# Two of the three parts of the keys go to the key stack by transfers issued from ACT

## Chip, cores and metric

The kernel runs on one core of a Trainium2 chip. The metric is the device time of one execution in microseconds (us); lower is better.

## What is computed

The reference is a decoder of four layers over 16 sequences of 256 tokens of width 128, with a context of 64 tokens. Each of its 12 blocks adds its result to `x` after a layer norm. Five blocks are attention with 16 heads of 8 dimensions: `a0` (all keys), `a1` and `a3` (causal), and `a2` and `a4` (keys and values from the context). Cut to one of them:

```
q, k, v = heads(norm(x) @ Wq), heads(src @ Wk), heads(src @ Wv)
score = einsum("bhqd,bhkd->bhqk", q, k) * scale          # + bias or mask
x = x + (softmax(score) @ v).merged @ Wo
```

The other blocks are two cross attentions, one attention over 38 fixed offsets, and four feed-forward blocks, most of them with routed experts.

## The kernel before

The unit of work is one block for one sequence, for example `("a1", 5)`; there are 192, and 80 of them are attention units (16 for each of `a0` to `a4`). Four streams (lanes) run side by side; unit n belongs to lane n modulo 4. A class `Plan` writes one order of steps for all lanes from a table of spans. Each engine (PE, ACT, DVE, POOL and SyncE, called SP) goes through its own share of these steps in that one order and waits on semaphores, so an instruction that waits holds up all later ones of its engine, those of other lanes too.

An attention unit has the steps `stats`, `norm`, `turn_norm`, `project`, `split`, `max`, `split_max`, `turn_max`, `core`, `back`, `turn`, `out`. The float32 queries and keys (`qk`, 512 columns of 128 partitions, 320 where the keys are the context) are written as a sum of three bfloat16 parts, in `split`:

- ACT (L1094, the helper `copy`) rounds `qk` to part 0 and signals `part0`;
- DVE (L1419) subtracts part 0 from `qk` into `res` and signals `res_ready`;
- ACT (L1094) rounds `res` to part 1 and signals `part1`;
- DVE (L1424) subtracts part 1 from `res` into part 2 and signals `parts_ready`.

The parts lie in `parts`, which the trace calls `work`. They have to be moved across partitions into two stacks, `q_stack` (`qs`) and `k_stack` (`ks`), where each head has 8 row groups, called slots: part 0 of the queries goes to three slots, part 1 to two, part 2 to one, and so it is with the keys, in other slots. Each move is one DMA. SP issues them all: after `part0` one of constant rows (L1909), three of q and three of k; after `part1` two of q and two of k; after `parts_ready` one of q and one of k (all at L1918): 13 for a unit. The first unit of each lane in each block has three more of constant rows (L1912, L1914). They increment `stack_ready[lane]`, and PE waits for the full count ahead of the first `max` matmul (L713 in a causal block, L730 in the others). SP also stores the maxima (`store_max`, L1934).

Behind the two copies of `split`, ACT goes on with other lanes: exponentials of `core` (L1131), which PE's value matmuls (L794, L804) read, and copies out of the accumulators (L1094). POOL works out 1/sqrt(variance) between the DVE steps `stats` and `norm`. ACT issues few DMAs: seven loads of a group of weights (L1240).

Of the kernel before, what the change touches and what calls it, by code (L numbers as in the profile page):

```python
# [11 lines left out]
SEQ = 256  # L12
# [66 lines left out]
for _g, _names in enumerate(LAYOUT):  # L79
# [3 lines left out]
    for _name, _cols in _names:  # L83
# [13 lines left out]
Q_SLOTS = {0: (2, 1, 3), 1: (1, 4, 2), 2: (0, 1, 1)}  # L97
K_SLOTS = {0: (0, 1, 3), 1: (3, 2, 2), 2: (4, 1, 1)}
# [6 lines left out]
ATT = {"a0": (SEQ, False, HD ** -0.5), "a1": (SEQ, True, P ** -0.5), "a2": (CTX, False, HD ** -0.5),  # L105
       "a3": (SEQ, True, None), "a4": (CTX, False, HD ** -0.5)}
# [57 lines left out]
def stream_of(s, b):  # L164

    return UNITS.index((s, b)) % STREAMS
# [173 lines left out]
def build_decoder(nc, x_in, context_in, mask_in, packed, packed_bf, rows_q, rows_k, rows_pb, image_q, image_k, image_kc, out,  # L340
                  units=UNITS):
    ctx = ExitStack()
    with ctx:
        def sb(name, shape, dt=F32):
            return ctx.enter_context(nc.sbuf_tensor(name, shape, dt))
# [34 lines left out]
        qs = sb("q_stack", [P, STREAMS, H // 2, SEQ], BF16)  # L380
        ks = sb("k_stack", [P, STREAMS, H // 2, SEQ], BF16)
# [25 lines left out]
        def both(at, *dims):  # L407

            n = int(np.prod(dims))
            v = work[:, 0:STREAMS * PART].rearrange("p (b n) -> p b n", b=STREAMS)[:, :, at:at + n]  # L410
            if len(dims) == 1:
                return v
            names = "xyz"[:len(dims)]
            return v.rearrange(f"p b ({' '.join(names)}) -> p b {' '.join(names)}", **dict(zip(names[1:], dims[1:])))
# [3 lines left out]
        parts = both(1024, 768).bitcast(BF16).rearrange("p b (c t) -> p b c t", c=3)  # L418
# [59 lines left out]
        def signal(name, keys, by=1):  # L478

            return Signal(sem(name), keys, by)  # L480

        def during(*names, only=None):

            return [tuple(key) for step, *key in plan.steps if step in names and (only is None or key[0] in only)]
# [23 lines left out]
        part0 = signal("part0", during("split"))  # L508
        res_ready = signal("res_ready", during("split"))
        part1 = signal("part1", during("split"))  # L510
# [3 lines left out]
        def on_lane(lane, step, *only):  # L514
            return [(s, b) for s, b in during(step, only=only or None) if stream_of(s, b) == lane]
# [3 lines left out]
        def first_of_lane(s, b):  # L519

            return firsts[stream_of(s, b)][s] == [(s, b)]

        stack_ready = [signal(f"stack_ready{n}", on_lane(n, "split"),
                              lambda s, b: 16 * (13 + 2 * first_of_lane(s, b))) for n in lanes]
# [63 lines left out]
        made_in = [(key[1], key[2] + 1 if step == "o_scores" else 0) for step, *key in plan.steps if step in ("o_project", "o_scores")]  # L588
        prod_ready = signal("prod_ready", [(b, 2 * i + n) for b, i in made_in if i < NSLOT // 2 for n in range(2)])
        prod_used = signal("prod_used", [(b, i) for _, b, i in during("o_scores")])  # L590
        osum_taken = signal("osum_taken", [(b, i) for _, b, i in during("o_scores")])
        L_ready = signal("L_ready", [(b, i) for _, b, i in during("o_scores")])
        ltok_ready = signal("ltok_ready", [(b, t, g) for _, b, t, g in during("o_turn")])
        lmax_ready = signal("lmax_ready", [(b, t) for _, b, t in during("o_max")])
# [491 lines left out]
        def _(act):  # L1086
# [6 lines left out]
            def copy(dst, src, done, **kw):  # L1093
                act.activation(dst, src, ACT.Copy, **kw).then_inc(done.s, 1)  # L1094
# [15 lines left out]
            def att_split(s, b):  # L1110
                lane = stream_of(s, b)
                n = SEQ + ATT[s][0]
                act.wait_ge(qk_ready.s, qk_ready.at(s, b))
                copy(parts[:, lane, 0, 0:n], qk[:, lane, 0:n], part0)
                act.wait_ge(res_ready.s, res_ready.at(s, b))
                copy(parts[:, lane, 1, 0:n], res[:, lane, 0:n], part1)

            def att_maxT(s, b):
                lane = stream_of(s, b)
                copy(negmT[0:3 * H, lane, :], see(banks, "maxT", s, b)[0:3 * H, 0:P].bitcast(BF16), negmT_ready)  # L1120
# [107 lines left out]
            def o_back(s, b, c):  # L1228
                lane = stream_of(s, b)
                n = min(2, 5 - 2 * c)  # L1230
                copy(PT[:, lane, 2 * c:2 * c + n, :].rearrange("p c t -> p (c t)"), see(banks, "oback", b, c)[:, 0:n * SEQ], PT_ready)

            emit = {"begin": begin, "turn_norm": norm, "split": att_split, "turn_max": att_maxT, "core": att_core, "turn": att_turn,
                    "cross_khat": cross_khat, "cross_scores": cross_scores, "cross_turn": cross_turn,
                    "cross_out": cross_out, "logits": ffn_logits, "chunk": ffn_chunk, "o_project": o_project, "o_scores": o_scores,
# [629 lines left out]
        def _(sp):  # L1865
            def after(sig, *key):
                sp.wait_ge(sig.s, sig.at(*key))
# [8 lines left out]
            for g in (8, 0):  # L1876
                a, n, to = GROUP[g]
# [20 lines left out]
            def slot_of(stack, lane, slot, n):  # L1898

                return stack[slot::8, lane, :, 0:n]  # L1900

            def split(s, b):

                lane, nk = stream_of(s, b), ATT[s][0]
                biased = int(s in ("a1", "a2"))
                for c, ready in ((0, part0), (1, part1), (2, parts_ready)):
                    after(ready, s, b)
                    if c == 0:
                        sp.dma_start(slot_of(qs, lane, 6, SEQ), rows_q[biased]).then_inc(stack_ready[lane].s, 16)  # L1909
                        if first_of_lane(s, b):  # L1910
                            keys = image_k[biased, 0, 0] if nk == SEQ else image_kc[0, 0, 0]
                            sp.dma_start(slot_of(ks, lane, 6, nk), keys).then_inc(constant_rows[lane].s, 16)  # L1912
                            for tile, n in ((qs, SEQ), (ks, nk)):
                                sp.dma_start(slot_of(tile, lane, 7, n), rows_q[0, :, 0:n]).then_inc(stack_ready[lane].s, 16)  # L1914
                    for tile, n, at, slots in ((qs, SEQ, 0, Q_SLOTS), (ks, nk, SEQ, K_SLOTS)):
                        first, step, count = slots[c]
                        for slot in range(first, first + step * count, step):
                            sp.dma_start(slot_of(tile, lane, slot, n),  # L1918
                                         parts[:, lane, c, at:at + n]).then_inc(stack_ready[lane].s, 16)
                if s == "a2":  # L1920
                    after(mask_ready, s, b)
                    if first_of_lane(s, b):
                        after(constant_rows[lane], s, b)
                    for odd in range(2):
                        sp.dma_start(ks[64 * odd + 6:64 * odd + 7, lane, :, 0:CTX],
                                     maskneg[0:H // 2, lane, :]).then_inc(mask_stored[lane].s, 16)
# [21 lines left out]
            sp.wait_ge(const_set, 15)  # L1948
            sp.wait_ge(images_set, 16 * 6)
            emit = {"split": split, "turn_max": store_max, "select": store}  # L1950
            for step, *key in plan.steps:
                if step in emit:
# [164 lines left out]
```

## Time and profile before

| | |
|---|---|
| median of 3 runs | 4171.18 us (4169.86 to 4171.28) |
| profiled execution | 4173.23 us, its span 4171.4 us |
| PE busy | 3472.2 us (83%) |
| DVE busy | 2871.5 us (69%) |
| ACT busy | 1567.4 us (38%) |
| mean granted TensorE clock | 0.918 of full speed |

The busy time of an engine doesn't contain its waits, and not the time in which it issues DMAs. The page's chain of work goes back from the last instruction to whatever released it; its shares say what the span passes through. SPq and ACTq are the instruction queues of SP and ACT, in which DMA issues are recorded.

### The profile page before, as it was taken

The numbers are of one execution on the slowest core, as the hardware profiler recorded it, in microseconds if no ns is written. First come the engines' busy times: TensorE is split into PE (matmuls) and PEld (weight loads), VectorE is DVE, ScalarE is ACT, GpSimd is POOL, SyncE is SP. The second block draws the span as 40 slices with busy tenths as digits, with TensorE's granted clock in tenths as the row PEclk, the third lists the DMA queues.
The fourth block names the chain that finished last, engine by engine and source line by source line (L and its number), as shares of the span: only waits on it lengthen the run. The fifth ranks groups of instructions, "written<-read, shape, count | busy, mean of one in ns | idle before, by whom it ended". The sixth has DMA issues, their size and how long they took to land.

```text
span 4171.4 us, 77110 instructions
## 1 busy us (share of the span) xinstructions
PE 3472.2 (83%) x27060; PEld 2580.5 (62%) x27060; DVE 2871.5 (69%) x8713; ACT 1567.4 (38%) x3422; POOL 836.3 (20%) x2836
## 2 busy tenths in 40 slices
PE   3666678888788789999999999976799998897667
PEld 1333467767444678888666666654688886454346
DVE  4776478888678456666888888856444445886566
ACT  1555554554355224444211111124433333453443
POOL 2111256676111220000001000011100000111123
PEclk8998579999899679999999999988899999998889
DMA  3111000000221000000010000011000001211110
GB/s 115 45 43 26 1 1 12 1 1 11 79 52 44 1 1 9 1 1 1 1 43 1 1 1 1 8 31 44 15 1 1 1 1 32 51 48 38 44 39 20
DMA packets 163957, 90.56 MB, mean 22 GB/s; under 512 B 48662, under 2 KB 160278, under 8 KB 162934
## 3 DMA queue, kind: packets, MB, share of 16 engines
q1 hardware_dynamic: 162570, 70.97, 6.9%
q10 hardware_dynamic: 1008, 14.65, 0.9%
q8 instruction: 223, 3.65, 0.4%
q14 instruction: 156, 1.28, 0.1%
HBM read 27.97 MB, written 2.30 MB: 7 GB/s over the span
## 4 chain that ended last, share of the span: by engine, by line
PE 49%; DVE 26%; issue 7%; POOL 6%; ACT 6%; SPq 4%; DMA 2%; DVEq 0%; ACTq 0%; POOLq 0%
PE banks L967 10%; PE banks L948 8%; PE banks L950 8%; SPq L1918 3%; DVE negm L1439 3%; PE banks L1064 3%; ACT work L1094 2%; PE banks L849 2%; POOL work L1841 2%; DVE negm L1436 2%; ACT work L1131 2%; PE banks L1052 2%; PE banks L825 1%; DVE k_stack L1788 1%; PE banks L662 1%
## 5 line engine op out<-in xcount | busy, mean ns | idle before, releaser
L967 PEld LDWEIGHTS banks<-weights,work 128*128 128x128 f32 (+1 forms) x4096 | 599.0, 196 | 109.8 <-DVE work L1664 36.8
L967 PE MATMUL banks<-weights,work 128*128 128x128 f32 (+1 forms) x4096 | 630.9, 284 | 28.3 <-ACT work L1200 21.9
L948 PE MATMUL banks<-xnT,weights 128*128 128x256 f32 x1984 | 616.0, 395 | 24.8 <-ACT work L1200 21.1
L1826 POOL TENSOR_SCALAR rstd<-var 128x2 int32<-128x2 int32 (+1 forms) x192 | 38.0, 198 | 2967.3 <-DVE var L1336 2965.2
L1131 ACT ACTIVATE work<-banks 128x384 f32<-128x384 f32 (+1 forms) x896 | 426.1, 536 | 371.0 <-PE banks L754 120.6
L950 PE MATMUL banks<-xnT,weights 128*128 128x256 f32 x1856 | 563.6, 386 | 0.0
L1094 ACT ACTIVATE work<-banks 128x512 f32<-128x512 f32 (+3 forms) x432 | 219.5, 515 | 634.7 <-PE banks L1019 412.7
L950 PEld LDWEIGHTS banks<-xnT,weights 128*128 128x128 f32 x1856 | 360.7, 194 | 51.3
L948 PEld LDWEIGHTS banks<-xnT,weights 128*128 128x128 f32 x1984 | 321.1, 196 | 49.1 <-ACT work L1200 24.2
L1685 DVE SCALAR_TENSOR_TENSOR x<-banks,gates,x 128x128 f32<-128x128 f32 x960 | 287.9, 344 | 57.9 <-PE banks L967 46.3
L1841 POOL TENSOR_SCALAR work<-work 128x256 f32<-128x256 f32 x256 | 293.0, 1144 | 141.7 <-ACT work L1198 128.4
L1674 DVE SCALAR_TENSOR_TENSOR work<-banks,work 128x256 f32<-128x256 f32 x352 | 144.8, 423 | 225.7 <-ACT work L1204 157.6
L1439 DVE TENSOR_REDUCE negm<-banks 128x2 f32<-128x512 f32 (+1 forms) x384 | 241.2, 683 | 68.9 <-PE banks L730 68.2
L1204 ACT ACTIVATE work<-banks 128x256 f32<-128x256 f32 x352 | 133.5, 384 | 322.9 <-PE banks L950 315.7
L1204 ACT ACTIVATE work<-banks,weights 128x256 f32<-128x256 f32 x320 | 148.5, 474 | 250.6 <-PE banks L950 232.1
L662 PE MATMUL banks<-weights,xn 128*128 128x128 f32 x384 | 93.9, 334 | 145.4 <-DVE xn L1348 143.3
L1198 ACT ACTIVATE work<-banks,f_b3p 128x256 f32<-128x256 f32 x256 | 121.0, 473 | 243.4 <-DVE work L1655 243.2
L1436 DVE TENSOR_REDUCE negm<-banks 128x1 f32<-128x256 f32 x512 | 211.5, 413 | 0.0
L1674 DVE SCALAR_TENSOR_TENSOR work<-banks,weights,work 128x256 f32<-128x256 f32 x320 | 148.9, 479 | 67.1 <-ACT work L1204 65.9
L1348 DVE TENSOR_SCALAR xn<-x,mv,rstd 128x128 f32<-128x128 f32 x384 | 116.3, 345 | 113.2 <-POOL rstd L1831 112.6
L1435 DVE TENSOR_REDUCE negm<-banks 128x1 f32<-128x128 f32 x512 | 144.7, 283 | 65.7 <-PE banks L719 64.4
L1052 PE MATMUL banks<-work,spread 64*128 64x256 f32 x1216 | 182.4, 404 | 0.0
(256 smaller groups left out, 6510.0 us busy)
## 6 DMA issues: line engine op xcount, KB each, us to landing
q_stack<-work SPq DMA_DIRECT2D x480, 64.0 KB, 2.0
k_stack<-work SPq DMA_DIRECT2D x288, 64.0 KB, 2.0
q_stack<-in_rows_q SPq DMA_DIRECT2D x100, 64.0 KB, 2.2
weights<-in_packed ACTq DMA_DIRECT2D x1, 4226.0 KB, 13.7
weights<-in_packed ACTq DMA_DIRECT2D x1, 3932.0 KB, 14.2
weights<-in_packed ACTq DMA_DIRECT2D x1, 3168.5 KB, 13.5
k_stack<-work SPq DMA_DIRECT2D x192, 16.0 KB, 1.8
q_stack<-negmT SPq DMA_DIRECT2D x160, 12.0 KB
```

Source lines behind the costliest of these rows:

```text
L948: mm = pe.matmul(ps[:, 0:SEQ], w(f"{f}_w1")[:, c * P:(c + 1) * P], xnT[:, lane, :], start=True, stop=True)
L950: mm = pe.matmul(ps[:, SEQ:2 * SEQ], w(f"{f}_w3")[:, c * P:(c + 1) * P], xnT[:, lane, :], start=True, stop=True)
L967: mm = pe.matmul(banks_t[:, acc, t * P:(t + 1) * P], hid[p0:p1, lane, chunk % 3, t * P:(t + 1) * P], w(f"{f}_w2")[p0:p1, chunk * P:(chunk ...
L1052: mm = pe.matmul(ps[:, u * SEQ:(u + 1) * SEQ], spread[rows, 2 * (k % 2) + u, :], PT[rows, lane, c, :], start=True, stop=True)
L1094: act.activation(dst, src, ACT.Copy, **kw).then_inc(done.s, 1)
L1131: act.activation(probs[:, lane, c % PROB_SLOTS, odd, 0:width], ps[:, 0:width], ACT.Exp, scale=HD ** -0.5 if s == "a3" else 1.0).then_inc(p ...
L1204: act.activation(sg[:, lane, c % 2, :], ps[:, 0:SEQ], ACT.Silu, bias=bias).then_inc(sg_ready.s, 1)
L1436: ins = dve.tensor_reduce(negm[:, lane, 1, heads], ps[:, P:3 * P], AX.X, ALU.max, negate=True)
L1439: ins = dve.tensor_reduce(negm[:, lane, :, heads], v, AX.X, ALU.max, negate=True)
L1674: dve.scalar_tensor_tensor(out=hid[:, lane, c % 3, :], in0=ps[:, SEQ:2 * SEQ], scalar=bias, in1=sg[:, lane, c % 2, :], op0=ALU.add, op1=AL ...
L1685: ins = dve.scalar_tensor_tensor(out=xt, in0=banks_t[:, banks.at("y", f, b, e)[0], t * P:(t + 1) * P], scalar=gates[:, lane * TT + t, e:e ...
L1841: pool.tensor_scalar(ub[:, lane, c % 2, :], ub[:, lane, c % 2, :], -6.0, 8.0, ALU.max, ALU.min).then_inc(u_ready.s, 1)
```

## The change

The key rows of parts 0 and 1, five DMAs of each unit, are issued from ACT. For this ACT waits for the end of its own copy, once for each of the two parts. SP keeps the constant rows, all query rows and the key row of part 2.

```
                 copy(parts[:, lane, 0, 0:n], qk[:, lane, 0:n], part0)
+                act.wait_ge(part0.s, part0.at(s, b))
+                key_rows(s, b, 0)
                 act.wait_ge(res_ready.s, res_ready.at(s, b))
                 copy(parts[:, lane, 1, 0:n], res[:, lane, 0:n], part1)
+                act.wait_ge(part1.s, part1.at(s, b))
+                key_rows(s, b, 1)
+
+            def key_rows(s, b, c):
+
+                lane, nk = stream_of(s, b), ATT[s][0]
+                first, step, count = K_SLOTS[c]
+                for slot in range(first, first + step * count, step):
+                    act.dma_start(ks[slot::8, lane, :, 0:nk],
+                                  parts[:, lane, c, SEQ:SEQ + nk]).then_inc(stack_ready[lane].s, 16)
...
-                    for tile, n, at, slots in ((qs, SEQ, 0, Q_SLOTS), (ks, nk, SEQ, K_SLOTS)):
+                    for tile, n, at, slots in ((qs, SEQ, 0, Q_SLOTS), (ks, nk, SEQ, K_SLOTS))[:2 if c == 2 else 1]:
                         first, step, count = slots[c]
                         for slot in range(first, first + step * count, step):
                             sp.dma_start(slot_of(tile, lane, slot, n),
```

`K_SLOTS` is `{0: (0, 1, 3), 1: (3, 2, 2), 2: (4, 1, 1)}`: three slots of part 0, two of part 1, one of part 2.

## Rows read from the trace of the kernel before

**Rows 1.** The page: busy time (us, share, instructions), and the chain's shares.
```profile
PE 3472.2 (83%) x27060; PEld 2580.5 (62%) x27060; DVE 2871.5 (69%) x8713; ACT 1567.4 (38%) x3422; POOL 836.3 (20%) x2836
...
PE 49%; DVE 26%; issue 7%; POOL 6%; ACT 6%; SPq 4%; DMA 2%; DVEq 0%; ACTq 0%; POOLq 0%
```

**Rows 2.** Line L1918: ns min/median/max; who waited for it (us, times).
```profile
L1918 SPq DMA_DIRECT2D k_stack<-work x480: 545/599/2440, 47.0 to 4034.2; - x160
...
  PEld banks L730: 39.5, 17
...
  PEld banks L713: 23.6, 15
...
DMA to landing us min/median/max: 1.8/2.0/11.0
```

**Rows 3.** Timeline of SP, one unit of a0: start, us, instruction.
```profile
168.49 0.56 SPq L1909 DMA_DIRECT2D q_stack<-in_rows_q  x1
...
176.14 0.60 SPq L1918 DMA_DIRECT2D k_stack<-work  x1
```

**Rows 4.** Line L1240 in the whole run, and the timeline at its first issues.
```profile
L1240 ACTq DMA_DIRECT2D weights<-in_packed x7: 334/335/450, 5.0 to 3578.8; - x7
...
5.16 0.43 SPq L1880 DMA_DIRECT2D pbias<-in_pos_bias  x1
5.39 0.45 ACTq L1240 DMA_DIRECT2D weights<-in_packed  x1
```

**Rows 5.** Waits for L1918, windows 40:126, 1040:1147, 3500:3596, 3885:3905 in turn.
```profile
  PEld banks L730: 15.2, 4
...
  PEld banks L713: 12.2, 4
...
  PEld banks L713: 7.4, 4
...
  PEld banks L730: 9.0, 1
```

**Rows 6.** The list of waits: us in total, times, longest us.
```profile
PEld banks L730 <- DMA k_stack<-work: 39.5, 17, 10.4
```

**Rows 7.** Chain in order of time, one unit of a0, a1, a2, a3, a4.
```profile
210.31 0.64 ACT work L1094
...
1259.47 0.64 ACT work L1094
...
2846.14 0.48 ACT work L1094
...
3693.83 0.64 ACT work L1094
...
3980.78 0.48 ACT work L1094
```

**Rows 8.** What line L1424 (DVE) waited for in the whole run: us, times.
```profile
  ACT work L1094: 56.1, 80
```

**Rows 9.** Timeline, units of a0, a1, a3, a4: in brackets the idle time before.
```profile
210.31 0.63 ACT L1094 ACTIVATE work<-work 128x512 bf16<-128x512 f32 x1 [0.83 <-DVE work L1419]
...
1259.47 0.63 ACT L1094 ACTIVATE work<-work 128x512 bf16<-128x512 f32 x1 [1.26 <-DVE work L1419]
...
1260.01 1.62 ACT L1131 ACTIVATE work<-banks 128x384 f32<-128x384 f32 x4
...
1262.16 0.62 PE L794 MATMUL banks<-work,vaug 128*9 128x256 f32 x8
...
3693.83 0.63 ACT L1094 ACTIVATE work<-work 128x512 bf16<-128x512 f32 x1 [1.01 <-DVE work L1419]
...
3695.36 0.62 PE L794 MATMUL banks<-work,vaug 128*9 128x256 f32 x8 [0.70 <-ACT work L1131]
...
3696.46 0.34 PE L719 MATMUL banks<-k_stack,q_stack 64*128 64x128 bf16 x6
...
3697.14 0.29 DVE L1435 TENSOR_REDUCE negm<-banks 128x1 f32<-128x128 f32 x1
...
3980.78 0.47 ACT L1094 ACTIVATE work<-work 128x320 bf16<-128x320 f32 x1 [0.63 <-DVE work L1419]
```

## Prediction

> **What bounds the kernel now.** The page comes first. PE is busy for 83% and ACT for 38% of the span, and the chain of work passes through SP's queue for 4% and DMA landings for 2%, through ACT for 6% [rows 1]. By these shares ACT has room and SP's queue is worth shortening. Neither says what one microsecond on either queue is worth, so I went to the stages. I took the line of the transfers next: one issue takes 599 ns of the issuing queue and lands 2.0 us later, and PE's weight loads stood still for it 32 times, 39.5 + 23.6 = 63.1 us in all [rows 2]. That is the most that a shorter SP queue can give back directly. The waits by window show where they are: 13 of them, 43.8 us, lie in the fill of a0, a1, a3 and at one unit of a4, where the first units of a block follow each other [rows 5]. Of the other 19.3 us most are 12 waits in the steady part of a0.
>
> The chain in order of time then decides. In the steady part of every attention block, where units follow each other at one period, it doesn't go through SP. It goes DVE L1419, ACT copy of part 1 (L1094), DVE L1424, and on through DVE; the reader finds ACT's second copy on the chain once a unit in all five blocks [rows 7]. I counted the units for which this holds: 12 in a0, 11 in a1, 13 in a2, 11 in a3, 11 in a4, together 58. (Those 12 waits of a0 cost nothing: the chain goes past them through stats, POOL's root and norm.) So the bound there is a ping-pong of ACT and DVE inside `split`, and DVE already stands 56.1 us for the copy, 0.70 us a unit [rows 8].
>
> **The change part by part.** *SP loses five issues.* From 168.49 to 176.74 SP's 13 issues take 8.25 us, a pitch of 0.64 us [rows 3]. With eight left it is done after 5.1 us, and the data-side end (part 2) is no later than that even if ACT is slowed as below. The stack is complete up to 5 x 0.64 = 3.2 us sooner. This is worth something only in the fills. Two waits there are long (the 9.0 us of a4, and the longest of the line, 10.4 us, in a0 [rows 6]) and give 3.2 us each; the other eleven hold 43.8 - 19.4 = 24.4 us and are partly shorter than 3.2 us, so I take a little over half of it, 14 us. Gain: 20 us. Its bounds are nothing (PE comes later itself) and 31 us (24.4 + 6.4, every wait gives all it can).
>
> *ACT gets five issues.* No issue of this shape from ACT is in the trace. From below it is bounded by ACT's issue of weights, 335 ns alone; from above by SP's issue of the same transfer, 599 ns, plus what overlap adds: ACT's issue beside an issue of SP took 450 instead of 335 ns [rows 2, 4], which makes 0.71 us. I take 0.60, the same transfer, and 0.64 us with the gap between issues.
>
> *The first three stand ahead of the copy of part 1.* They begin when part 0 is signalled, 0.03 us after its end, and last 3 x 0.64 = 1.92 us, so the copy of part 1 starts 1.95 us after the end of the copy of part 0. Now it starts after 0.83 us (a0), 1.26 (a1), 1.01 (a3) and 0.63 (a4, and a2 alike) [rows 9], in which the subtraction is done. So it comes later by 1.12, 0.69, 0.94 and 1.32 us, and so does L1424, and DVE with it, which has other lanes' reductions and additions queued behind it and is the chain.
>
> *The last two stand ahead of all of ACT's other work.* They add 2 x 0.64 us and about 0.1 us, since ACT now waits for its own copy to end and can't start the next activation under it: 1.38 us. In a1 four exponentials follow (1260.01, 1.62 us, to 1261.63) and PE's values use them at 1262.16 [rows 9], 0.53 us of slack; they come 0.69 + 1.38 = 2.07 us later, PE 1.5 us. In a3 PE already waits 0.70 us for the exponentials (3695.36), so it goes 0.94 + 1.38 = 2.3 us later; the next scores (3696.46 + 0.34 = 3696.80) are reduced at 3697.14 [rows 9], 0.34 us of slack, so DVE is late by about 1.9 us. In a0, a2 and a4 I read enough slack and leave the first delay as the whole.
>
> The sum: a0 12 x 1.12 = 13.4; a1 11 x 1.5 = 16.5; a2 13 x 1.32 = 17.2; a3 11 x 1.9 = 20.9; a4 11 x 1.32 = 14.5. Together 82.5 us. Less the 20 us of the fills: +62.5 us. On the span of 4171.4 us (the profiled execution took 4173.23, within 0.05% of the median) that is 4234 us, and on the median of 4171.18 the same.
>
> *With the bounds.* At 0.335 us an issue (pitch 0.375) the copy of part 1 is later by 0.33 us in a0, nothing in a1, 0.15 in a3 and 0.53 in a2 and a4, and the exponentials by 0.85 us more: 4 + 3 + 7 + 8 + 6 = 28 us, less 20: 4179 us. At 0.71 us (pitch 0.75) each unit loses some 0.4 us more, 23 us: 4257 us. *The loads of weights* sit on ACT's queue too: one unit of a1 follows such a load, and its slowest issue has the largest duration of the line, 2440 ns [rows 2]. From ACT such an issue holds up the exponentials; a few microseconds at two units, inside the range.
>
> **The rivals.** *A, faster: the cover is enough.* If three ACT issues fit into the time in which ACT waits for the subtraction anyway, nothing is lost in the steady parts and the fills give 20 to 26 us: about 4148 us. For it: ACT's only issues are short, 335 ns alone [rows 4]. The case turns at a pitch of about 0.34 us, where cost and gain are both 20 us. Against it: in a2 and a4 the cover is only 0.63 us, which three issues exceed even at 335 ns, and the last two issues have no cover.
>
> *B, no difference.* Cost and gain cancel, with issues of 0.3 to 0.4 us: 4163 to 4180 us.
>
> *C, much slower: the two queues take turns.* If issues of SP and ACT exclude each other, ACT's three run between three or four of SP's, at a pitch of 1.28 us. The copy of part 1 is later by 3 x 0.64 = 1.92 us more, 58 x 1.92 = 111 us, and the 20 us of the fills are lost as well, since 13 issues take as long as before: 4234 + 131 = 4365 us. Against it: the SP issue at 5.16 took 0.43 us and the ACT issue begun inside it at 5.39 took 0.45 us, neither of them doubled [rows 4]; these two load from memory, though, and are not transfers within the core's own buffers.
>
> The Trainium skill ("Perfetto Trace Analysis", DMA Instruction — HWDGE) says that an issue first waits for a lock and then has the descriptor generator, which two queues share, to itself; that is rival C. By the overlap shown it holds for a small part of an issue at most, and I give it a low chance. The same skill ("DMA: Bandwidth & Descriptors", Issuing engines are not separate DMA queues) says that issuing from several engines saves only the sequencer's time to initiate; by it nothing but the 3.2 us above is to be had.
>
> **How the numbers follow.** The forecast has 0.68, A 0.12, B 0.08, C 0.12. A measurement of this kernel can tell 0.2% (8 us) from no change. Faster: A, 0.12. Within 0.2%: B, and nothing of the others, 0.08. Slower: the forecast and C, 0.80. The forecast's own range is 4179 to 4257 us. For eight times in ten the range goes down to 4165, which takes in B, and up to 4325, which takes in a forecast with more loss behind the two last issues and a part of C. Predicted: 4234 us.
>
> **What the profile after would show.** The wait of DVE L1424 for ACT grows from 56.1 to about 140 us (80 units with 1.1 us more each, the mean delay of the 58). The key transfers appear on ACTq with about 0.6 us each. The idle time ahead of the copy of part 1 is about 1.95 us after the end of part 0's copy in every block. PE's waits for L1918 in the fills fall from 43.8 to some 24 us, and those in steady a0 go. The period of a unit in a0 grows by about 1.1 us, in a2 and a4 by 1.3, in a1 by 1.5, in a3 by 1.9. It would be wrong if an ACT issue were far from 0.6 us in either direction, if SP's own issues grew beside ACT's, or if the periods grew by less than the copy's delay: then the chain has slack that I haven't seen.

## Result and profile after

The kernel after takes 4378.84 us (median of 4 runs, 4376.32 to 4386.69) against 4170.95 us before (4 runs, 4169.86 to 4171.28): a ratio of 1.0502, 95% interval 1.0484 to 1.0520. It is slower, as forecast, but by 208 us instead of 63. The forecast's own range ended at 4257 us, and the wider one at 4325 us.

The page of the kernel after; the lines answer to [rows 1].

```profile
PE 3585.3 (82%) x27060; PEld 2607.7 (60%) x27060; DVE 2881.6 (66%) x8713; ACT 1564.7 (36%) x3422; POOL 835.7 (19%) x2836
...
PE 56%; DVE 19%; ACT 8%; issue 6%; POOL 6%; ACTq 5%; DMA 1%; SPq 0%; DVEq 0%; POOLq 0%
```

ACT does the same 1565 us of work, and PE with the same 27060 matmuls is busy for 113 us more. That is a first sign of something that isn't a queue: the same matmuls take longer. In the chain SP's 4% and half of the DMA's 2% are gone, 5% on ACT's queue (5% of 4374.5 us is some 220 us) have come, and PE has taken over from DVE.

The moved issues on ACT, by line: ns min/median/max of one issue.

```profile
L1127 ACTq DMA_DIRECT2D k_stack<-work x400: 539/640/1867, 42.3 to 4228.3; - x134
```

SP's remaining issues (L1930, formerly L1918): who waited for them, us and times; and DVE's subtraction L1436 (formerly L1424), which waits for the copy of part 1. They answer to [rows 2, 8].

```profile
L1930 SPq DMA_DIRECT2D q_stack<-work x480: 531/598/1927, 44.9 to 4229.0; - x160
...
  PEld banks L730: 9.9, 2
...
  PEld banks L713: 0.5, 1
```

```profile
  ACT work L1094: 160.5, 80
```

So far everything is near its forecast: an ACT issue takes 0.64 us and not 0.60, PE's weight loads wait 10 us for the stack instead of 63, and DVE's wait for the copy is 160 us where I expected some 140.

Where the time went is seen by block. The block length is from the first to the last of its 16 copies of part 0 on ACT's timeline, the period is the median of the last ten differences between such copies. Both are my working from the timelines, in us.

| | a0 | a1 | a2 | a3 | a4 |
|---|---|---|---|---|---|
| period before | 20.51 | 17.92 | 13.85 | 18.72 | 11.36 |
| period after | 27.31 | 21.55 | 14.16 | 23.88 | 13.51 |
| growth, forecast | 1.1 | 1.5 | 1.3 | 1.9 | 1.3 |
| growth, measured | 6.8 | 3.6 | 0.3 | 5.2 | 2.2 |
| block after less before | +71.7 | +28.6 | +13.0 | +55.8 | +22.0 |

In a2 the periods vary from one unit to the next (12.5 to 14.7 us before), so the median says little there; the mean of the last ten grew by 0.9 us. The five blocks make 191 of the 203 us by which the span grew. One whole period of a0 stands in the chain of the kernel after, in order of time (start, us, what):

```profile
205.48 0.52 ACT work L1094
206.03 0.55 ACTq L1127
206.60 0.71 ACTq L1127
207.35 0.79 ACTq L1127
208.18 0.64 ACT work L1094
208.84 0.54 ACTq L1127
209.41 0.87 ACTq L1127
210.33 0.61 ACT work L1094
...
232.79 0.52 ACT work L1094
```

The reader is to see three things. The copy of part 0 at 205.48 comes again at 232.79, 27.31 us later. The five issues, 206.03 to 208.18 and 208.84 to 210.33, are all on the chain, 3.6 us. And behind them comes no DVE work of `split` but another lane's copy out of an accumulator (210.33), for which PE's `back` matmuls (L825) have been waiting. Beside it stands PE's timeline in the kernel after (start, us, instruction, in brackets the idle time before), and then the same place in the kernel before.

```profile
210.98 1.97 PE L825 MATMUL banks<-weights,work 128*128 128x128 f32 x8 [4.07 <-ACT work L1094]
...
223.72 0.66 PE L662 MATMUL banks<-weights,xn 128*128 128x128 f32 x2 [2.25 <-DVE xn L1360]
225.28 1.22 PE L685 MATMUL banks<-xnT,weights 128*128 128x256 f32 x2
```

```profile
211.48 1.09 PE L825 MATMUL banks<-weights,work 128*128 128x128 f32 x8 [1.09 <-ACT work L1094]
...
220.03 0.39 PE L730 MATMUL banks<-k_stack,q_stack 64*128 64x256 bf16 x4 [1.26 <-DMA k_stack<-work]
...
223.24 0.41 PE L662 MATMUL banks<-weights,xn 128*128 128x128 f32 x2 [1.63 <-DVE xn L1348]
224.13 0.70 PE L685 MATMUL banks<-xnT,weights 128*128 128x256 f32 x2
```

L825 waited for ACT before the change too, 1.09 us, so PE had no slack towards ACT there. Now it waits 4.07 us, and the same eight matmuls take 1.97 instead of 1.09 us. Behind L825 comes DVE's `rinv`. It did not wait for PE before (first line), and waits 1.33 us now (second line):

```profile
212.85 0.25 DVE L1458 RECIPROCAL rinv<-banks 128x16 f32<-128x16 f32 x1
```

```profile
212.14 0.26 DVE L1470 RECIPROCAL rinv<-banks 128x16 f32<-128x16 f32 x1 [1.33 <-PE banks L825]
```

The table of windows says why the matmuls are slower (window, us, busy time of PE, PEld, DVE, ACT, POOL, then the granted clock, the DMA share and GB/s), for the kernel before and the kernel after:

```profile
180.00:340.00 160.00, 103.40 (x1206) 55.28 (x1209) 126.32 (x301) 93.42 (x186) 18.79 (x97) 1.00 0.17 44
```

```profile
180.00:340.00 160.00, 108.97 (x902) 58.63 (x904) 97.90 (x229) 68.09 (x140) 15.21 (x78) 0.74 0.13 34
```

902 matmuls keep PE busy for longer than 1206 did. In steady a0 TensorE had its full clock, 2.4 GHz, all the time; now the mean granted clock is 0.74, so for half of the time it is at its lower level, 1.2 GHz. What it did before each fall was to wait, 4.07 us ahead of L825 and 2.25 us ahead of L662. The Trainium skill ("TensorE: Matmul & The Clock Gate", Part 1: The HAM clock gate) gives TensorE's clock an idle and a busy state, at these two levels, and says that its recent activity decides between them; the durations here agree, 1.97 to 1.09 and 1.22 to 0.70.

In a1 both groups of issues are seen at work: the first three delay the copy of part 1, and the last two the exponentials. One unit, first the chain of the kernel after, then ACT's timeline, then PE's:

```profile
1237.89 0.64 ACT work L1094
1238.62 0.69 DVE work L1436
...
1240.04 0.34 DVE negm L1448
```

```profile
1239.84 1.64 ACT L1143 ACTIVATE work<-banks 128x384 f32<-128x384 f32 x4 [1.32 <-issue]
```

```profile
1240.48 0.58 PE L713 MATMUL banks<-constants_bf 128*128 128x256 bf16 x2 [3.03 <-DVE negm L1448]
...
1242.40 1.04 PE L794 MATMUL banks<-work,vaug 128*9 128x256 f32 x8
```

What ends PE's wait of 3.03 us is DVE's L1448, and DVE comes late because L1436 had to wait for the copy of part 1. The chain takes this way in three units of a1. In ten others it goes through all five issues and the exponentials (L1143) to PE's L713. PE is at the lower level behind the wait: L794 takes 1.04 us, and 0.62 in [rows 9]. In the steady part of the other blocks the mean granted clock falls too: from 0.99 to 0.89 in a1 (1150 to 1330 us before, 1200 to 1380 after), from 1.00 to 0.85 in a3 (3600 to 3780, 3700 to 3880) and from 0.90 to 0.75 in a4 (3910 to 4020, 4110 to 4220).

In a2 (13 units) and a4 (11) the chain takes the path that I had forecast for them, over the first three issues, the copy of part 1 and DVE; here one unit of a4:

```profile
4156.38 0.81 ACTq L1127
...
4157.23 0.48 ACT work L1094
...
4157.81 0.49 DVE work L1436
```

In a3 (14 units) it goes through all five issues and the exponentials to PE's L794, as forecast as well. Only in a0 (12 units) does it take a way that the forecast didn't have.

### The profile page after: what moved, and what is told of

Its sections match the earlier page's. It is cut to its first block, busy times and chain, and to the rows that moved or that the text cites. A ratio compares the mean times of both kernels' runs of the same rounds, so it can differ in the third digit from the quotient of the medians.

```text
span 4374.5 us, 77110 instructions
## 1 busy us (share of the span) xinstructions
PE 3585.3 (82%) x27060; PEld 2607.7 (60%) x27060; DVE 2881.6 (66%) x8713; ACT 1564.7 (36%) x3422; POOL 835.7 (19%) x2836
## 3 DMA queue, kind: packets, MB, share of 16 engines
q14 instruction: 156, 1.28, 0.1%
## 4 chain that ended last, share of the span: by engine, by line
PE 56%; DVE 19%; ACT 8%; issue 6%; POOL 6%; ACTq 5%; DMA 1%; SPq 0%; DVEq 0%; POOLq 0%
PE banks L967 9%; PE banks L948 8%; PE banks L950 7%; ACTq L1127 5%; ACT work L1094 3%; PE banks L1064 3%; ACT work L1143 3%; PE banks L794 2%; PE banks L849 2%; PE banks L825 2%; POOL work L1853 2%; PE banks L713 2%; PE banks L1052 1%; PE banks L719 1%; PE banks L662 1%
## 5 line engine op out<-in xcount | busy, mean ns | idle before, releaser
L967 PE MATMUL banks<-weights,work 128*128 128x128 f32 (+1 forms) x4096 | 631.6, 284 | 29.0 <-ACT work L1212 22.2
L1143 ACT ACTIVATE work<-banks 128x384 f32<-128x384 f32 (+1 forms) x896 | 422.9, 538 | 506.1 <-PE banks L797 132.2
L794 PE MATMUL banks<-work,vaug 128*9 128x256 f32 x1536 | 142.4, 449 | 94.9 <-ACT work L1143 94.2
L662 PE MATMUL banks<-weights,xn 128*128 128x128 f32 x384 | 93.5, 332 | 145.7 <-DVE xn L1360 144.4
L1448 DVE TENSOR_REDUCE negm<-banks 128x1 f32<-128x256 f32 x512 | 211.7, 413 | 0.0
## 6 DMA issues: line engine op xcount, KB each, us to landing
weights<-in_packed ACTq DMA_DIRECT2D x1, 3168.5 KB, 13.4
```

What stands on the lines that cost most here:

```text
L794: pe.matmul(out_of(h), vaug[:, lane, 0, h, :], probs_of(h)[:, 0:SEQ], start=True, stop=False)
L967: mm = pe.matmul(banks_t[:, acc, t * P:(t + 1) * P], hid[p0:p1, lane, chunk % 3, t * P:(t + 1) * P], w(f"{f}_w2")[p0:p1, chunk * P:(chunk ...
L1143: act.activation(probs[:, lane, c % PROB_SLOTS, odd, 0:width], ps[:, 0:width], ACT.Exp, scale=HD ** -0.5 if s == "a3" else 1.0).then_inc(p ...
```

## Experiments

All times are medians; each ratio is to the kernel before, measured beside it. Unless said otherwise the edit is made to the kernel after.

**Part 0 alone and part 1 alone.** Which of the two groups of issues costs what? In the first, ACT issues the three key rows of part 0 and SP keeps those of part 1; in the second it is the other way round.

```diff
-                act.wait_ge(part1.s, part1.at(s, b))
-                key_rows(s, b, 1)
...
-                    for tile, n, at, slots in ((qs, SEQ, 0, Q_SLOTS), (ks, nk, SEQ, K_SLOTS))[:2 if c == 2 else 1]:
+                    for tile, n, at, slots in ((qs, SEQ, 0, Q_SLOTS), (ks, nk, SEQ, K_SLOTS))[:1 if c == 0 else 2]:
```

> Three of the five key transfers from ACT (part 0), those of part 1 back on SP. Theory Q (what stands ahead of ACT's work for the other lanes counts: the copies out of the accumulators and the exponentials behind split): the copy behind split comes some 1.4 us later than before instead of 2.8 us, so somewhat less than half of the 208 us is lost, 60 to 100 us over the kernel before (4230 to 4270). Theory P (the step of the prediction: the delay of the copy of part 1 on DVE's chain is what counts): this delay is here in full, so most of the loss stays, over 150 us (above 4320).

> Two of the five key transfers from ACT (part 1), those of part 0 back on SP. The copy of part 1 is not delayed. Theory Q: the work behind split comes 1.5 us later, 60 to 100 us over the kernel before. Theory P: no delay on DVE's chain, within 10 us of the kernel before or a little faster.

Part 0 alone: 4285.12 us, 1.0280 (1.0250 to 1.0310). Part 1 alone: 4250.27 us, 1.0197 (1.0161 to 1.0232). So they cost 115 and 81 us; the first lies between the ranges of the two theories, the second in that of Q. Their sum, 196 us, is near the 208 us only as a whole: by block the two make 18 us in a1 where the change costs 29, and 35 in a3 where it costs 56, but 26 in a2 where it costs 13.

The second result shows that the delay of the copy of part 1 isn't the only path. With part 1 alone DVE's wait for the copy is 56.1 us, exactly that of [rows 8], and 81 us are lost all the same. They are lost where other lanes' work follows the issues: the period grows by 3.4 us in a0, 2.1 in a1, 2.7 in a3, and by 0.1 or less in a2 and a4. With part 0 alone it grows by 4.2, 1.9, 1.6, 1.2 and 2.3 us (a0 to a4): the losses of a2 and a4 belong to part 0, as forecast.

**All five behind part 1.** The copy of part 1 isn't held up here, but other work is held up for longer.

```diff
                 copy(parts[:, lane, 0, 0:n], qk[:, lane, 0:n], part0)
-                act.wait_ge(part0.s, part0.at(s, b))
-                key_rows(s, b, 0)
...
                 act.wait_ge(part1.s, part1.at(s, b))
+                key_rows(s, b, 0)
                 key_rows(s, b, 1)
```

> All five key transfers from ACT, but all of them behind the copy of part 1, which is not delayed any more. Theory Q: ACT's work behind split now waits for five issues with no cover by the subtraction, 3.6 us later than before against 2.8 us in the changed kernel: as slow as the changed kernel or slower, 4380 to 4450. Theory P: the chain through the copy of part 1 is as before, so the time is that of the kernel before, 4160 to 4200.

4380.62 us, 1.0509 (1.0479 to 1.0540): the same loss as in the change, with DVE's wait for the copy back at 56.2 us. ACT's timeline in this kernel, and one place on PE's:

```profile
212.09 0.63 ACT L1094 ACTIVATE work<-work 128x512 bf16<-128x512 f32 x1 [0.83 <-DVE work L1430]
212.74 3.27 ACTq L1126 DMA_DIRECT2D k_stack<-work  x5
216.06 0.60 ACT L1094 ACTIVATE work<-banks 128x512 f32<-128x512 f32 x1 [3.35 <-issue]
```

```profile
189.40 1.97 PE L825 MATMUL banks<-weights,work 128*128 128x128 f32 x8 [4.54 <-ACT work L1094]
```

The copy of part 1 starts after 0.83 us as in [rows 9]; the five issues take 3.27 us; the accumulator's copy stands behind them, and PE for it. So a loss of this size needs no delay of the copy of part 1. The equal total hides a difference between the blocks, though: a0 loses 77.0 us, a1 39.0, a2 nothing (-0.1), a3 56.9 and a4 22.2. In a2, where the change cost 13.0 us, the loss was the delay of that copy, as forecast. In a4 it is as large as before by another path: there the chain now goes through the five issues, the exponentials (L1142) and PE's values (L804).

**No DMA from ACT at all.** Does the loss come from ACT's time or from the queues? The kernel before keeps all transfers on SP, and ACT does extra copies of 0.6 us into a spare tile, each waited for, in the places of the issues.

```diff
+                act.wait_ge(part0.s, part0.at(s, b))
+                stand_in(3)
...
+                act.wait_ge(part1.s, part1.at(s, b))
+                stand_in(2)
...
+                    act.activation(spare[:, :, :], ones[:, :].unsqueeze(1).to_broadcast([P, 4, P]), ACT.Copy).then_inc(spare_done, 1)
+                    act.wait_ge(spare_done, spared[0])
```

> The kernel before with all transfers on SP; ACT does three plain copies of about 0.64 us where the changed kernel issues the part 0 rows, and two where it issues those of part 1, each waited for. The copies write a tile that nobody reads. No transfer moves queues. Theory Q (ACT's time is the cause): 4370 to 4400, since the 20 us of the fills aren't gained either. Theory C (the two queues disturb each other, landings and issues get longer): most of the loss is gone, below 4280.

4349.65 us, 1.0435 (1.0405 to 1.0465). Without one transfer moved, 180 of the 208 us are there, so rival C's mechanism can't be the main cause. It is 29 us less than the change, and 20 less than I expected. The table of windows and PE's timeline:

```profile
180.00:340.00 160.00, 104.91 (x976) 56.39 (x968) 105.83 (x247) 96.12 (x186) 15.08 (x78) 0.80 0.15 39
```

```profile
208.13 1.97 PE L827 MATMUL banks<-weights,work 128*128 128x128 f32 x8 [3.74 <-ACT work L1096]
...
220.47 0.41 PE L664 MATMUL banks<-weights,xn 128*128 128x128 f32 x2 [2.10 <-DVE xn L1362]
221.35 0.70 PE L687 MATMUL banks<-xnT,weights 128*128 128x256 f32 x2
```

The clock falls with the wait of 3.74 us and, at this place, not behind that of 2.10 us (L687 takes 0.70 us, not 1.22). The period of a0 is 24.72 instead of 27.31 us. Whether the whole of the 29 us is this second fall and the somewhat longer issues (0.54 to 0.87 us in the chain above), or partly queues in each other's way, wasn't separated.

**Filling PE's waits.** If the low clock is a part of the loss, matmuls whose result nobody uses should give it back: 16 ahead of the wait of `back`, 8 ahead of the wait of `norm`, in all attention blocks first (the diff), then with `if s == "a0"` in both places.

```diff
+            def keep_busy(ps, n):
+                for _ in range(n):
+                    pe.matmul(ps[:, 0:2 * P], wb("identb"), cb[:, 0:2 * P], start=True, stop=True)
...
                 _, ps, full = take(banks, ("norm", s, b), xnT_ready, s, b)
+                if s in ATT:
+                    keep_busy(ps, 8)
                 pe.wait_ge(xn_ready.s, xn_ready.at(s, b))
...
+                    if t == 0:
+                        keep_busy(ps, 16)
+                        pe.wait_ge(osp_ready.s, osp_ready.at(s, b, 1))
```

> The changed kernel with matmuls that nobody reads on PE in two of its waits: 16 of 256 bfloat16 columns ahead of the wait for the accumulators' copy (back), 8 ahead of the wait for the normalised tokens (turn_norm) of the attention units. They write banks that the step's own transposes overwrite. Theory K (part of the loss is TensorE's clock, which falls to half behind a wait of 4 us in a0): the granted clock of steady a0 rises from 0.75 to over 0.9, its period falls from 27.3 to 23 to 25 us, and the whole to 4310 to 4355. Without K: the time stays at 4379 or grows by what the fillers cost.

> The changed kernel with the filler matmuls in block a0 alone (16 ahead of the accumulators' copy, 8 ahead of the normalised tokens), where both waits are longer than the fillers. Theory K (the clock carries part of the loss): the a0 block takes 344 us as it did with fillers everywhere, against 382 us in the changed kernel, and the whole is 35 to 45 us faster than the changed kernel: 4335 to 4345. Without K: 4379 or more.

In all blocks: 4474.24 us, 1.0736 (1.0712 to 1.0761), a clear miss for the whole. For a0 it held: its period went from 27.31 to 23.82 us, its clock in the window from 0.74 to 0.97. In the other blocks the periods grew to 23.93 (a1), 15.81 (a2), 26.25 (a3) and 16.03 us (a4). There PE had no wait left behind the 16 fillers, and was late by the fillers themselves. One place in a1, where nothing stands between the fillers and L833, and one in a0, where 2.23 us of waiting are left behind them:

```profile
1179.80 1.91 PE L657 MATMUL banks<-constants_bf 128*128 128x256 bf16 x16
1181.55 1.04 PE L833 MATMUL banks<-weights,work 128*128 128x128 f32 x8
```

```profile
247.50 1.10 PE L833 MATMUL banks<-weights,work 128*128 128x128 f32 x8 [2.23 <-ACT work L1102]
```

L833 is L825 of the change, at 1.10 instead of 1.97 us. In a0 alone: 4349.04 us, 1.0441 (1.0414 to 1.0468), 30 us less than the change (25 by the two ratios) and a little short of the 35 to 45 that I expected; a0's block goes from 382.2 to 343.1 us, its period to 23.66 us, its clock in the window to 0.95. So of the 71.7 us that a0 lost, 39 come back when PE's waits are filled and most of the clock with them. The other 33 are a delay that the clock doesn't cure: the period is still 3.15 us longer than before, and 2.98 us is what the five issues had added to the wait of L825.

**One row alone.** From the kernel before, ACT issues one of the five, the last key row of part 0 (`for slot in (2,)` in `key_rows`, and one slot fewer on SP).

> Only one of the five transfers from ACT, the third key row of part 0. It takes 0.67 us with its wait, and ACT waits for the subtraction for 0.63 to 1.26 us there, so nothing stands ahead of other lanes' work that did not before. Theory Q: within 8 us of the kernel before, 4163 to 4175, and if it shows at all, faster by up to 8 us (13 waits of the fills, 0.64 us each). A theory in which any issue from ACT costs, covered or not, gives a fifth of the loss, some 40 us.

4173.66 us, 1.0009 (0.9995 to 1.0022), no difference. By block it is a sum of both signs: a0 +17.6 us (its period is 22.24 us), a1 -5.2, a3 -8.5 us. So the expected time came out, but not for the expected reason: a0 does lose, and other blocks make up for it. In a0 PE waits 2.25 us for `xn` here, in nearly every unit, and the clock of the window is 0.88, much as in the next kernel.

**The same five from POOL.** POOL has little to do in an attention block (19% busy over the whole). What does the earlier stack give when ACT is left alone?

```diff
+            def key_rows(s, b):
+                lane, nk = stream_of(s, b), ATT[s][0]
+                for c, ready in ((0, part0), (1, part1)):
+                    after(ready, s, b)
+                    first, step, count = K_SLOTS[c]
+                    for slot in range(first, first + step * count, step):
+                        pool.dma_start(ks[slot::8, lane, :, 0:nk],
+                                       parts[:, lane, c, SEQ:SEQ + nk]).then_inc(soft_ready[lane].s, 16)
...
                     pe.wait_ge(stack_ready[lane].s, stack_ready[lane].at(s, b))
+                    pe.wait_ge(soft_ready[lane].s, soft_ready[lane].at(s, b))
```

> The five key transfers are issued from POOL in place of ACT, with a semaphore of their own for each lane; ACT and DVE do in split what they did in the kernel before. Theory Q: ACT's share of the loss is gone. What POOL's issues cost is not in any trace here; they stand ahead of the root of later units, which is on the chain in a0, a2 and a4. If the five take under 4 us: 4150 to 4200. If they take 1.2 us each and more, the root is late by some microseconds a unit: 4200 to 4350.

4153.56 us, 0.9967 (0.9956 to 0.9979): a little faster. Against the change it is 225 us, with the same eight transfers left on SP; that is what the placement on ACT, behind its own waits, costs more than that on POOL. The line of POOL's issues, POOL's timeline, and the table of windows:

```profile
L1865 POOL DMA_DIRECT2D k_stack<-work x400: 525/525/699, 42.4 to 4008.2; - x134
```

```profile
213.36 2.63 POOL L1865 DMA_DIRECT2D k_stack<-work  x5 [9.30 <-ACT work L1096]
```

```profile
180.00:340.00 160.00, 110.61 (x1112) 59.09 (x1101) 116.50 (x278) 84.66 (x173) 37.50 (x134) 0.89 0.15 40
```

Again a0 is slower, period 22.19 instead of 20.51 us, and its clock is 0.89, though ACT and DVE have nothing more to do. The others gain (blocks: a0 +16.0, a1 -16.2, a2 -1.0, a3 -11.2, a4 -4.1 us). PE's timeline:

```profile
227.28 0.41 PE L663 MATMUL banks<-weights,xn 128*128 128x128 f32 x2 [2.23 <-DVE xn L1350]
228.84 1.06 PE L687 MATMUL banks<-xnT,weights 128*128 128x256 f32 x2
```

At this place of the kernel before PE waited 1.26 us for the stack and later 1.63 us for `xn`, and kept its clock. With the stack early the first wait is gone and the second is 2.23 us in one piece. Behind it the clock falls, and L687 takes 1.06 us, where the same matmuls (L686) took 0.59 before. It would be too simple to say that a single wait of this length is the cause. The kernel before has one such unit too, and kept its clock in it:

```profile
182.23 0.41 PE L662 MATMUL banks<-weights,xn 128*128 128x128 f32 x2 [2.25 <-DVE xn L1348]
```

What differs is that there most units have shorter waits (1.28 to 2.15 us in the ten others from 141 to 347 us), and in the POOL kernel each has 2.23 us. And in every second unit of a0 in the POOL kernel the clock also falls ahead of the `back` matmuls (1.97 us instead of 1.09), behind a wait of 1.09 us that the kernel before has as well. The runs show that the clock is lost with the early stack, and below that filling 1.05 us of the wait for `xn` brings it back; they don't show which property of the waits decides.

**Deferred issues.** From the kernel before, ACT notes the five rows and issues one ahead of each of its next steps, the rest ahead of the unit's `max`. The ACT time is the same, but part 0 or 1 is long complete when its issue comes.

```diff
+                pending.extend((s, b, c, slot) for c in (0, 1) for slot in slots_of(c))
...
+                if step == "max":
+                    while any(p[:2] == tuple(key[:2]) for p in pending):
+                        key_row()
                 if step in emit:
+                    if pending:
+                        key_row()
                     emit[step](*key)
```

> All five transfers from ACT, but put off: none inside split, then one ahead of each of ACT's next steps, the rest at the place of the unit's first max. The number of issues and ACT's time for them are those of the changed kernel (5 x 0.64 us a unit); only what stands behind them in one piece is different. Theory Q with the single long wait as its cause (and the clock behind it): the loss falls to less than half, 4190 to 4280. A theory by which ACT's time as such is missing (it is busy 36%): the loss stays, 4350 to 4400.

4173.83 us, 1.0009 (0.9998 to 1.0021). Both theories had expected a loss, 20 to 110 us by the milder one, and there is none in the sum. It has both signs again: a0 loses 20.5 us (period 22.40 us, clock 0.88, a wait of 2.2 us for `xn` in every unit), a1 gains 9.5, a3 4.6 and a4 2.1 us. That ACT's time for the issues costs so little here is explained by its timeline:

```profile
217.08 0.63 ACT L1094 ACTIVATE work<-work 128x512 bf16<-128x512 f32 x1 [0.83 <-DVE work L1440]
217.08 0.54 ACTq L1129 DMA_DIRECT2D k_stack<-work  x1
217.67 0.60 ACT L1094 ACTIVATE work<-banks 128x512 f32<-128x512 f32 x1
```

An issue and an activation that stands before it run at the same time: the queue goes on to the issue at once, and the next activation starts 0.59 us later, against 0.54 us without an issue in [rows 9] (1259.47 to 1260.01). In the change each group of issues follows a wait for the end of ACT's own copy, so no activation runs under it.

**Early stack and a kept clock together.** The POOL kernel and the deferred one, each with 8 fillers ahead of `norm`'s wait in a0.

```diff
                 _, ps, full = take(banks, ("norm", s, b), xnT_ready, s, b)
+                if s == "a0":
+                    keep_busy(ps, 8)
                 pe.wait_ge(xn_ready.s, xn_ready.at(s, b))
```

> Key transfers of parts 0 and 1 from POOL, and 8 filler matmuls ahead of the normalised tokens in a0. With the stack earlier, PE there has one wait of 2.2 us in place of two of 1.3 and 1.6 us, and the clock falls behind it. Theory K: the period of a0 goes back from 22.2 to about 20.5 us, 10 or more units give 15 to 20 us: 4133 to 4140, faster than both kernels. Without K: 4154 or some microseconds more.

> The five transfers from ACT put off behind its next steps, and the 8 filler matmuls in a0. Theory K: the period of a0 goes from 22.4 to about 20.5 us, the whole from 4174 to 4153 to 4160: the change as such, the transfers on ACT, would then be a small gain when nothing stands behind them and the clock is held. Without K: 4174 or more.

POOL: 4134.63 us, 0.9923 (0.9903 to 0.9942), the fastest kernel of all, ahead of both. Deferred: 4146.80 us, 0.9951 (0.9932 to 0.9970), some microseconds better than I expected. The period of a0 is 20.44 us in both. So the issues on ACT as such, put off, leave a gain, 12 us less than those on POOL; where these 12 us go wasn't separated. The window of the POOL kernel, and PE's timeline in the deferred one, where the fillers take 1.05 us out of the wait and L831 (L825 of the change) is at 1.09 us:

```profile
180.00:340.00 160.00, 111.75 (x1268) 60.47 (x1268) 125.71 (x305) 94.22 (x189) 41.34 (x144) 1.00 0.17 45
```

```profile
216.08 1.05 PE L657 MATMUL banks<-constants_bf 128*128 128x256 bf16 x8
218.30 0.44 PE L668 MATMUL banks<-weights,xn 128*128 128x128 f32 x2 [1.18 <-DVE xn L1375]
...
227.15 1.09 PE L831 MATMUL banks<-weights,work 128*128 128x128 f32 x8 [1.16 <-ACT work L1100]
```

## Why the prediction was right in direction and wrong in size

*The bound named.* A ping-pong of ACT and DVE in `split`, 58 units. It holds for a part of the loss. In the kernel after the chain goes over the three issues, the copy of part 1 and DVE in a2 and a4, and a2's loss is gone when that copy isn't delayed. It isn't the bound of everything behind `split`: with the copy on time in all blocks, 81 us are lost by two issues and 211 by five.

*SP loses five issues, gain 20 us.* The waits for the stack fell further than forecast. With ACT left alone the whole gains 16 us (POOL's kernel); four blocks gain 32.5 us together and a0 gives 16 back, at a clock of 0.89. With the fillers in a0 the gain is 31 us, at the upper bound that I had named. The fillers alone weren't tried on the kernel before, whose clock is 1.00 in steady a0 but 0.81 in its fill (40 to 130 us), so a part of the 31 us may be theirs.

*The price of an issue, 0.60 us.* 0.64 us, inside the bounds. With the gaps it is 0.73 us on a0's chain, where I had 0.64.

*The first three ahead of the copy of part 1.* The copy came 2.19 us after the end of the other (205.99 to 208.18), forecast 1.95. That was near, and DVE's wait with it. Part 0 alone cost 115 us, though, since the three issues hold up the rest of ACT's work too.

*The last two: "In a0, a2 and a4 I read enough slack and leave the first delay as the whole."* This is the step that failed. It held for a2 and a4, where part 1 alone adds 0.1 us or less to a period. In a0 it was false: PE's L825 already waited 1.09 us for ACT's copy of the accumulator, so the delay of ACT went on to PE in full, 2.98 us a unit (part 1 alone adds 3.4 us to the period). The loss was 71.7 us where I had 13.4, the largest single piece of the miss. I had looked for the consumers of the exponentials and not of that copy.

*The same step in a1 and a3, 1.5 and 1.9 us.* Their slack was read at one unit of the timeline, and only for the first consumer. Measured are 3.6 and 5.2 us, 28.6 and 55.8 us by block instead of 16.5 and 20.9. The mechanism was right, ACT's exponentials in most units; the size wasn't. The lower clock (0.89 and 0.85) has a part in it, but how large it is there stays open: fillers in these blocks cost more than they gave.

*What was missing altogether* is TensorE's clock, a term that the sum put at nothing. In a0 the stretch from the copy of part 0 to DVE's first step behind `back` (`rinv`) grew from 4.00 us (208.85 to 212.85) to 6.80 us (205.34 to 212.14). PE's waits of 1.09 and 1.63 us became 4.07 and 2.25 us, the clock fell with both, and a period grew by 6.8 us, 4 us more than this stretch. By the experiment in a0 alone the clock is some 39 us of the block.

*a2 and a4.* Forecast 17.2 and 14.5 us, measured 13.0 and 22.0. The path was as forecast in both. In a2 the size was near; in a4 the period grew by 2.2 us instead of 1.3, with the clock falling from 0.90 to 0.75, which the sum hadn't either.

*The rivals.* A (covered) and B (cancels) didn't happen with this placement; with the deferred one the sum is B's, by another way. C's time, 4365 us, is near the result and its mechanism is not: ACT's five issues take 3.6 us in the chain above, 0.73 us each, not 1.28, and 180 us are lost with no transfer moved.

## What to carry to other kernels

An issue cost ACT next to nothing while an activation ran under it, and its full time when it stood behind a wait for ACT's own last result; so put it where its data is already complete, or on an engine that idles there. To price a delay of an in-order engine, take every consumer of everything behind it, and look in each stage for one that already waits for this engine: it takes the delay in full, as L825 did. Whether a wait is worth anything still has to be read from what follows: PE's waits for the stack in steady a0 vanished, and with the clock held the period was only 0.07 us shorter. And ask of each wait of TensorE that grows whether the clock is kept, even if the change makes something come earlier.

## What the hardware showed that I had not expected

- Removing a wait can cost. With the stack early, PE's waits for it in a0 went (1.26 us at the place shown) and the wait for `xn` was 2.23 us in every unit; the granted clock in a0 fell from 1.00 to 0.89, and the period grew from 20.51 to 22.19 us. Eight matmuls without use, 1.05 us, brought back 1.00 and 20.44 us. The length of a single wait doesn't tell: the kernel before kept its clock at one of 2.25 us, and the kernel with extra ACT copies at one of 2.10 us.
- An issue from ACT and a running activation overlap: both start at 217.08, the issue lasts 0.54 us and the activation 0.63 us, and the next activation comes only 0.05 us later than without the issue.
- Issues of SP and ACT hinder each other little: SP's median is 598 ns beside ACT's 640, against 599 ns before [rows 2]. The Trainium skill ("Perfetto Trace Analysis", DMA Instruction — HWDGE) has each issue wait for a lock and then hold the shared descriptor generator alone. The traces agree with it at most for a small part of an issue: single issues of 0.71 to 0.87 us are in the chain above, and none near twice 0.6 us in that unit; the largest of the line is 1.87 us.
- The same transfer issued from POOL is recorded with 0.525 us of POOL, five of them with 2.63 us, less than on SP or ACT; spans on POOL are rough in this profile.
